# Norm steps, transposes and products of the small turned passes cut into banks and thirds

### Which function is being tuned?

```python
def _L0_attn_ref(...):            # tail
    out = out @ proj_w + proj_b
    out = _layernorm(out, ln2_g, ln2_b)
    return out

def _L0_ffn_ref(...):
    sx = jnp.einsum('bsh,ndh->bnsd', x, hl_w) + hl_b[None, :, None, :]
    ...
    hn = layernorm(mixed + resid, ln_g, ln_b)          # over 16 features of a head
    f_n = jnp.transpose(hn, (0, 2, 1, 3)).reshape(b, s, h)
    fx = f_n.reshape(b, s, nh, d)
    pm = fx == 0
    hx = jnp.where(pm, 0.0, fx @ fc1_w.T + fc1_b)
    hx = jax.nn.relu(hx)
    hx = jnp.where(pm, 0.0, hx @ fc2_w.T + fc2_b)
    hx = layernorm(hx + fx, fnorm_g, fnorm_b)
    fout = hx.reshape(b, s, h)
    fg = jax.nn.softmax(fout @ fgate_w.T, axis=-1)
    return (fout.reshape(b, s, nh, d) * fg[..., None]).reshape(b, s, h)

def _L1_attn_ref(...):            # tail
    x_attn = _layernorm(x_f32 + attn_out @ proj_w + proj_b, ln1_g, ln1_b)
    h = jax.nn.gelu(x_attn @ w1 + b1, approximate=False)
    out = _layernorm(x_attn + h @ w2 + b2, ln2_g, ln2_b)
    return out.astype(x.dtype)
```

### Which lines change?

A helper `affine_part` does the norm's last two steps (times gamma, plus beta) for a range of tiles. `TurnedPasses.vector` can be given it as `last`: it then runs those steps bank by bank and raises `source_ready` once for each bank, and `turn` waits for each bank. `by_token` raises `product` once for each of its three result banks, and `take` does VectorE's first step on the product bank by bank. In the gate stage the second layer's source is released by thirds (1, 2 and 2 banks). In the MLP stage the second product is counted after every second chunk.

```diff
--- before.py
+++ after.py
@@ -149,6 +149,17 @@
     link(dve.tensor_tensor(out, out, weight, ALU.mult))
+def affine_part(dve, link, x, gamma, beta, n=1):
+    def part(c):
+        own = x[:, c, :].rearrange("p t (n d) -> p (t n) d", n=n)
+        shape = [Q, n * (c.stop - c.start), gamma.shape[1]]
+        link(dve.tensor_tensor(own, own, wide(gamma.unsqueeze(1), shape), ALU.mult))
+        return dve.tensor_tensor(own, own, wide(beta.unsqueeze(1), shape), ALU.add)
+    return part
 def affine(dve, link, x, gamma, beta):
     link(dve.tensor_tensor(x, x, gamma, ALU.mult))
     link(dve.tensor_tensor(x, x, beta, ALU.add))
@@ -185,15 +196,25 @@
         n = Q * len(self.banks[k][1])
         eng_copy(self.srcT[0:D, 5 * Q * k:5 * Q * k + n], self.ps[0:D, k, 0:n]).then_inc(done, 1)
-    def vector(self, dve, j, meanwhile=None):
-
-        dve.sem_inc(self.source_ready, 1)
+    def vector(self, dve, j, meanwhile=None, last=None, counted=False):
+        if last is not None:
+            for k, tiles_k in self.banks:
+                last(slice(tiles_k[0], tiles_k[-1] + 1)).then_inc(self.source_ready, 1)
+        elif not counted:
+            dve.sem_inc(self.source_ready, 5)
         for k in (0, 2, 4):
             dve.wait_ge(self.turned, 5 * j + k + 1)
             self.copy(dve.tensor_copy, k, self.copied_v)
         if meanwhile is not None:
             meanwhile()
-        dve.wait_ge(self.product, j + 1)
+    def take(self, dve, j, width, step):
+        for r in range(3):
+            dve.wait_ge(self.product, 3 * j + r + 1)
+            step(self.ps[0:Q, 5 + r, 0:8 * width].rearrange("p (t n) -> p t n", t=8), slice(8 * r, 8 * r + 8), r)
     def scalar(self, act, j):
         for k in (1, 3):
@@ -201,8 +222,8 @@
             self.copy(act.copy, k, self.copied_s)
     def turn(self, pe, j, src):
-        pe.wait_ge(self.source_ready, j + 1)
         for k, tiles_k in self.banks:
+            pe.wait_ge(self.source_ready, 5 * j + k + 1)
             for n, i in enumerate(tiles_k):
                 mm = pe.transpose(self.ps[0:D, k, Q * n:Q * n + Q], src[:, i, :], self.ident[0:Q, 0:Q])
             mm.then_inc(self.turned, 1)
@@ -221,7 +242,8 @@
             for i in tiles_k:
                 mm = pe.matmul(self.ps[0:Q, 5 + i // 8, width * (i % 8):width * (i % 8) + width],
                                self.srcT[0:rows, Q * i:Q * i + Q], weight, start=True, stop=True)
-        mm.then_inc(self.product, 1)
+                if i % 8 == 7:
+                    mm.then_inc(self.product, 1)
     def result(self, width):
         return self.ps[0:Q, 5:8, 0:8 * width].rearrange("p b (t n) -> p b t n", t=8)
@@ -783,7 +805,6 @@
                 live = sg.sb("live", [Q, TT, D])
                 sta = sg.sb("st", [Q, 4, TT * 4])
                 by_head = lambda buf: buf.rearrange("p t (n d) -> p (t n) d", d=16)
-                rows_h = lambda row: wide(row.unsqueeze(1), [Q, TT * 4, 16])
                 weights = (w["l0f_fc1"][:, :], w["l0f_fc2"][:, :], w["l0f_fgate"][:, :])
                 block = sg.block()
@@ -810,17 +831,24 @@
                     rb = resid[:, :, :].rearrange("p t d -> p (t d)").unsqueeze(1)
                     link(dve.tensor_tensor(yb, yb, wide(rb, [Q, B, T * D]), ALU.add))
                     layer_norm(dve, link, by_head(xa), by_head(ya[:, :, :]), by_head(sqa[:, :, :]), sta, 1e-8)
-                    affine(dve, link, by_head(xa), rows_h(rows["l0f_g"]), rows_h(rows["l0f_b"]))
-
-                    passes.vector(dve, 0, lambda: link(dve.tensor_scalar(live[:, :, :], xa, 0.0, None, ALU.not_equal)))
-                    link(dve.scalar_tensor_tensor(in_banks(ya[:, :, :]), passes.result(D), 0.0, in_banks(live[:, :, :]),
-                                                  ALU.max, ALU.mult))
-                    passes.vector(dve, 1)
-                    link(dve.tensor_tensor(in_banks(ya[:, :, :]), passes.result(D), in_banks(live[:, :, :]), ALU.mult))
-                    link(dve.tensor_tensor(xa, xa, ya[:, :, :], ALU.add))
+                    passes.vector(dve, 0, lambda: link(dve.tensor_scalar(live[:, :, :], xa, 0.0, None, ALU.not_equal)),
+                                  affine_part(dve, link, xa, rows["l0f_g"], rows["l0f_b"], 4))
+                    def rectify(src, c, r):
+                        link(dve.scalar_tensor_tensor(ya[:, c, :], src, 0.0, live[:, c, :], ALU.max, ALU.mult))
+                        dve.sem_inc(passes.source_ready, (1, 2, 2)[r])
+                    def mask_and_add(src, c, r):
+                        link(dve.tensor_tensor(ya[:, c, :], src, live[:, c, :], ALU.mult))
+                        link(dve.tensor_tensor(xa[:, c, :], xa[:, c, :], ya[:, c, :], ALU.add))
+                    passes.take(dve, 0, D, rectify)
+                    passes.vector(dve, 1, counted=True)
+                    passes.take(dve, 1, D, mask_and_add)
                     layer_norm(dve, link, by_head(ya[:, :, :]), by_head(xa), by_head(sqa[:, :, :]), sta, 1e-8)
-                    affine(dve, link, by_head(ya[:, :, :]), rows_h(rows["l0f_fg"]), rows_h(rows["l0f_fb"]))
-                    passes.vector(dve, 2)
+                    passes.vector(dve, 2, None, affine_part(dve, link, ya[:, :, :], rows["l0f_fg"], rows["l0f_fb"], 4))
+                    dve.wait_ge(passes.product, 9)
                     link(dve.tensor_copy(in_banks(fgate[:, :, :]), passes.result(4)))
                     softmax_first(dve, link, fgate[:, :, :], sta)
                     dve.sem_inc(vector_done, 1)
@@ -1091,12 +1119,11 @@
                     link = Chain(dve, vchain)
                     passes.ones(dve, link)
                     passes.vector(dve, 0)
-                    link(dve.tensor_tensor(in_banks(ya), passes.result(D), in_banks(xa), ALU.add))
+                    passes.take(dve, 0, D, lambda src, c, r: link(dve.tensor_tensor(ya[:, c, :], src, xa[:, c, :], ALU.add)))
                     layer_norm(dve, link, xa, ya, sqa[:, :, :], sta, 1e-5)
-                    affine(dve, link, xa, over_tiles(rows["l1a_g1"]), over_tiles(rows["l1a_b1"]))
-
-                    passes.vector(dve, 1, lambda: link(dve.tensor_tensor(ya, xa, over_tiles(rows["l1a_b2"]), ALU.add)))
-                    link(dve.tensor_tensor(in_banks(ya), passes.result(D), in_banks(ya), ALU.add))
+                    passes.vector(dve, 1, lambda: link(dve.tensor_tensor(ya, xa, over_tiles(rows["l1a_b2"]), ALU.add)),
+                                  affine_part(dve, link, xa, rows["l1a_g1"], rows["l1a_b1"]))
+                    passes.take(dve, 1, D, lambda src, c, r: link(dve.tensor_tensor(ya[:, c, :], src, ya[:, c, :], ALU.add)))
                     layer_norm(dve, link, xa, ya, sqa[:, :, :], sta, 1e-5)
                     affine(dve, link, xa, over_tiles(rows["l1a_g2"]), over_tiles(rows["l1a_nb2"]))
                     link(dve.tensor_tensor(ha, ha, xa, ALU.add))
@@ -1126,7 +1153,8 @@
                             for c in range(2):
                                 mm = pe.matmul(ps[0:Q, 5 + i // 8, D * (i % 8):D * (i % 8) + D], hidden[:, c, Q * i:Q * i + Q],
                                                w["l1a_w2"][:, c, :], start=(c == 0), stop=(c == 1))
-                        return mm
+                        if n % 2 == 1:
+                            mm.then_inc(passes.product, 1)
                     for u, (n, c) in enumerate(units):
                         if u >= 4:
@@ -1135,7 +1163,7 @@
                                   passes.srcT[:, CH * Q * n:CH * Q * n + CH * Q], start=True, stop=True).then_inc(up_ready, 1)
                         if c == 1 and n >= 1:
                             down(n - 1)
-                    down(NC - 1).then_inc(passes.product, 1)
+                    down(NC - 1)
         def top_two(dve, link, values, top, index, where, hot):
@@ -1814,7 +1842,7 @@
                 @block.vector
                 def _(dve):
                     link = Chain(dve, vchain)
-                    dve.sem_inc(passes.source_ready, 1)
+                    dve.sem_inc(passes.source_ready, 5)
                     for k in (0, 2, 4):
                         dve.wait_ge(passes.turned, k + 1)
                         passes.copy(dve.tensor_copy, k, passes.copied_v)
@@ -2594,13 +2622,13 @@
                 link = Chain(dve, vchain)
                 passes.ones(dve, link)
                 passes.vector(dve, 0)
-                link(dve.tensor_copy(in_banks(ya), passes.result(D)))
+                passes.take(dve, 0, D, lambda src, c, r: link(dve.tensor_copy(ya[:, c, :], src)))
                 layer_norm(dve, link, xa, ya, sqa[:, :, :], sta, 1e-5)
                 affine(dve, link, xa, over_tiles(rows["l0a_g2"]), over_tiles(rows["l0a_b2"]))
                 link(dve.tensor_tensor(ha, ha, xa, ALU.add))
                 layer_norm(dve, link, xa, ha, sqa[:, :, :], sta, 1e-5)
                 passes.vector(dve, 1)
-                link(dve.tensor_copy(in_banks(ya), passes.result(D)))
```

(1 more changed line is left out.)

### What did one profiled run look like?

The page is one execution under the profiler, slowest core; times in us unless marked ns, Lnnn a source line. Parts: engine busy times, 40 slices in busy tenths (PEclk is TensorE's granted clock), DMA queues, the critical chain, the costliest instruction groups (busy, mean ns, idle before and its releaser), DMA issues. The chain is left out here.

```text
span 2899.5 us, 37779 instructions
## 1 busy us (share of the span) xinstructions
PE 2098.4 (72%) x14604; PEld 1410.7 (49%) x14604; DVE 1717.7 (59%) x3444; ACT 760.4 (26%) x1565; POOL 121.2 (4%) x336
## 2 busy tenths in 40 slices
PE   4676672793788888844663996975878887967938
PEld 4665660563544544444552655862334343446626
DVE  2323336636666566365347536565998898867466
ACT  1121221120344445300111431223312323122214
POOL 2000000000100100000102200000000000000000
PEclk9855665795678678555555556995555555567969
DMA  3101002000000000000000000003000000000000
GB/s 81 37 1 36 36 1 53 6 1 0 1 1 1 1 1 1 1 0 0 1 1 0 1 1 1 1 1 77 13 7 7 7 1 0 1 1 1 1 1 9
DMA packets 15478, 28.36 MB, mean 10 GB/s; under 512 B 7756, under 2 KB 13635, under 8 KB 14549
## 3 DMA queue, kind: packets, MB, share of 16 engines
q1 hardware_dynamic: 14787, 25.87, 3.4%
q0 software_dynamic: 512, 0.03, 0.0%
HBM read 22.95 MB, written 2.95 MB: 9 GB/s over the span
## 5 line engine op out<-in xcount | busy, mean ns | idle before, releaser
L2033 DVE TENSOR_REDUCE l2a_score<-ps 128x96 f32<-128x1536 f32 (+2 forms) x252 | 391.9, 1598 | 60.0 <-PE ps L1945 34.8
L1942 PE MATMUL ps<-l2a_moving,l2a_steady 60*128 60x512 bf16 x684 | 243.3, 613 | 57.5 <-ACT l2a_moving L2132 26.8
L631 ACT ACTIVATE l0f_probs_t<-ps 96x384 f32<-96x384 f32 x336 | 159.5, 489 | 176.8 <-PE ps L559 118.3
L716 DVE TENSOR_REDUCE l0f_neg_max<-ps 96x1 f32<-96x288 f32 (+4 forms) x240 | 129.4, 552 | 108.3 <-PE ps L539 100.1
L559 PE MATMUL ps<-l0f_qT,l0f_kT 99*96 99x384 bf16 x336 | 137.2, 418 | 11.5 <-DVE l0f_qT L623 9.4
L539 PE MATMUL ps<-l0f_kT,l0f_qT 96*96 96x288 bf16 (+4 forms) x448 | 141.1, 358 | 3.8 <-DVE l0f_neg_half L716 3.8
L1986 PEld LDWEIGHTS ps<-l2a_v,l2a_weightT 128*128 128x128 f32 (+3 forms) x400 | 93.4, 321 | 39.7 <-issue 32.5
L1986 PE MATMUL ps<-l2a_v,l2a_weightT 128*128 128x64 f32 (+3 forms) x400 | 109.7, 433 | 0.0
L536 PE MATMUL ps<-mask,ident 96*96 96x96 bf16 (+2 forms) x304 | 82.9, 273 | 33.8 <-DVE l0f_neg_max L716 17.6
L2097 ACT ACTIVATE l2a_powers<-l2a_best,l2a_neg_max 128x8 f32<-128x8 f32 x72 | 21.6, 301 | 311.4 <-DVE l2a_neg_max L2055 311.4
L1963 PE MATMUL ps<-pack_w,l2a_weight 128*128 128x128 f32 x200 | 62.3, 436 | 55.4 <-DVE l2a_weight L2050 47.6
(11 more groups left out here) (676 smaller groups left out, 4708.3 us busy)
## 6 DMA issues: line engine op xcount, KB each, us to landing
fno_mixw<-in_fw_mix SPq DMA_DIRECT2D x4, 2304.0 KB
txt_weights<-in_pack_up SPq DMA_DIRECT2D x2, 1294.0 KB, 12.1
l_parts<-l2p_split SPq DMA_DIRECT2D x8, 216.0 KB, 5.1
l_loose_q<-l_parts SPq DMA_DIRECT2D x24, 72.0 KB, 2.5
l_loose<-l_parts SPq DMA_DIRECT2D x8, 216.0 KB
l_loose<-in_c_sum_moving SPq DMA_DIRECT2D x1, 936.0 KB
l_loose<-in_c_sum_moving SPq DMA_DIRECT2D x1, 864.0 KB
pack_w<-in_pack_w SPq DMA_DIRECT2D x1, 752.0 KB, 4.8
```

Source lines behind the costliest of these rows:

```text
L631: act.activation(probs_t[:, j % (2 * G), :, :], ps[0:Q, 4 + j % 2, 0:E * Q].rearrange("p (e n) -> p e n", e=E), ACT.Exp).then_inc(probs_re ...
L716: dve.tensor_reduce(out, src, AX.X, ALU.max, negate=True).then_inc(reduced, 1)
L1942: mm = pe.matmul(dst, steady[rows_p, b % 2, 128 * t:128 * t + 128], moving[rows_p, b % 2, 512 * u:512 * u + 512], start=True, stop=(u < t))
L2033: dve.tensor_reduce(score[:, i % 3, R * u0:R * u1], src, AX.X, ALU.max).then_inc(reduced, 1)
```

### What were the times without the change?

| | before |
|---|---|
| median of 3 runs | 2898.81 us |
| the profiled execution's own time | 2901.32 us |
| its span | 2899.5 us |
| mean granted TensorE clock | 0.655 |
| busy: TensorE matmul / VectorE / ScalarE | 72% / 59% / 26% |

### What was expected?

VectorE and TensorE waiting for each other in three small stages was taken as the bound; savings of 3.2 + 1.2 + 4.2 + 2.1 + 1.9 = 12.6 us from 2898.8 gave 2886 us, 8 times in 10 between 2879 and 2894.

### What happened to the run time?

New time over old: 0.9935, so faster.

The kernel after takes 2876.97 us in the median of 14 runs (2864.53 to 2890.72); the kernel before, in the same comparison, takes 2897.63 us (14 runs, 2880.62 to 2909.69). The two medians differ by 20.7 us. The ratio, estimated over all runs, is 0.9935 with a 95% interval of 0.9912 to 0.9957: 19 us less, somewhere between 12 and 26. The profiled execution after has a span of 2885.5 us, 14.0 less than the 2899.5 before.

A forecast was written before the change was run, and what follows sets the result against it.

The forecast's parts named there:

- All of the change lies on the path, at the lower clock: In three small stages VectorE and TensorE alternate and wait, so all counts; TensorE clock 0.5 before and after.
- Product taken by thirds: Only 0.69 us instead of 1.75 behind the last matmul: 1.06 us, four times; 2.1 us in the gate's second pass.
- Second gate turn by thirds: Gate stage: three banks released while the product runs, so about 1.9 us of TensorE's 1.98 us wait go.
- Last norm steps by banks: Product starts after about 5.9 us, not 7.5, in gate passes one and three (1.6 saved each); MLP 1.2 saved.
- The rival: Later TensorE stretch: half a slice falling from clock 0.9 to 0.5 takes 65 us, not 36; chance of slower 0.04.

### Why was the prediction right or wrong?

The forecast was 2886 us, 12.6 us less than before, within 2879 to 2894. The kernel took 2877.0 us: faster, as forecast, but 9 us below the forecast and 2 us below the range. The ratio, 0.9935 (0.9912 to 0.9957), is a gain of 12 to 26 us, so the forecast gain stands at the lower end of what was measured.

**The main cause of the measured gain** is that TensorE and VectorE wait less for each other in three small serial stages. The first projection stage, the gate stage and the MLP stage fell from 65.2, 136.7 and 114.5 us to 63.2, 128.2 and 110.4, by 14.8 us summed over the stretches inside them, and a second profile of the kernel after gave 63.2, 128.1 and 110.4. With the norm steps by banks alone the stages were 6.6 us shorter, with the product and the gate's second turn by thirds alone 8.3; they add up.

Point by point:

- *All of the change lies on the path, at the lower clock.* Right. In the changed stages the granted clock was 0.50 to 0.52 before and after, and the stages as wholes became 14.6 us shorter, nearly all of the 14.8 saved inside them.
- *Product taken by thirds: 1.06 us each, four times, and 2.1 us in the gate's second pass.* Right: 2.0 us in the projection stage, 0.99 and 1.07 in the MLP, 2.05 in the gate.
- *Second gate turn by thirds: 1.9 us.* Nearly right: 2.17 us. Product start to turn start went from 9.82 to 7.65 us; the wait of 1.98 us is gone, and the first transpose also overlaps the end of the last matmul.
- *Last norm steps by banks: 1.6 us in each of two gate passes and 1.2 in the MLP.* This is the step that failed, and it failed in size: it gave 2.22, 2.21 and 2.12 us, 6.55 instead of 4.4. I priced ten instructions with a wait between each, about 5.1 us. The change waits only inside a pair. In the trace a multiplication or addition over 320 elements that waits for the one before starts 0.52 us after it, one that does not wait 0.41 us after, before the other has ended (0.49 us). So the ten steps took 4.50 us, and the product came after 5.28 us instead of my 5.9. The two whole-array steps had taken 3.58 us with 3.92 us of transposes and copies behind them until the product; now 4.50 us are followed by 0.78. The cut puts 0.92 us more VectorE work on the path and takes 3.14 us of transposes and copies off it. In the MLP the three copies behind them, none of which waits for the one before, took 1.67 us instead of the 1.85 that their single durations add up to: 6.32 us instead of my 7.1. There the stretch before the change was also 8.44 us long and not my 8.3. With each addition waited for and then counted by an instruction of its own, the ten steps took 5.64 us, and the gate stage was 2.3 us longer than in the whole change.

  The Trainium skill says, in *VectorE: DVE Perf Modes*, section *The DRAIN you can't avoid*, that an instruction which is not held starts earlier than the pipeline flush would let it; the 0.41 against 0.52 us agree. The same section tells of eight copies in a row that were as fast with a semaphore after each as without; here the wait costs 0.11 us an instruction, and the measurement decides.

With that term mended the sum is 14.8 us and the time 2884 us, inside my range. Of the 9.2 us between forecast and measurement it accounts for 2.2, and the kernel before, 1.2 us faster in this comparison than in the three runs that I started from, for another 1.2. The other 5.9 us I can trace to no stage, and my range was too narrow for them. Only three runs, 8 us apart, were there when I set it; the 14 runs of the kernel before span 29 us and those after 26. Stages that no kernel here changes move as much: over eight profiles the Fourier stages took 437.4 to 450.3 us, layer 0's feed-forward attention 492.6 to 508.3 and layer 1's attention over 96 tokens 192.6 to 201.9. In the last of these it is the granted TensorE clock that does it: the kernel before had a burst of the upper clock there in one execution (195.3 us, mean clock 0.53) and none in another (201.9 us, 0.50). In the Fourier stages the mean clock does not follow the length (437.4 us at 0.68, 450.3 us at 0.71), and what moves them stays open.

*The rival, that moved timing would lower the clock of a later stretch and cost up to 29 us,* seemed to have come true in the first profile after, whose attention over 96 tokens was 6.6 us longer. It had not: the kernel before showed the same 201.9 us without any edit.

What stays open is whether the change gains a few microseconds more outside the three stages. The measured gains, 19 us at first and 22 us in the repeat (ratio 0.9925, 0.9899 to 0.9952), both lie above 14.8. The kernel whose saved time was put back as dead work, which should have been as slow as before, still came out at 0.9971 (0.9941 to 1.0), while the kernel before against itself gave 0.9997 (0.9971 to 1.0022). Each interval admits what the three stages alone give, the padded kernel's only at its edge, and all three lean the same way.

The profiles can't decide it. Outside the three stages the two of before have 2583.1 and 2570.5 us and the two of after 2583.7 and 2568.3, a spread far wider than 4 us; over all eight it is 2558.7 to 2583.7.

The mean granted clock of every run says a little more. In the repeat the kernel before averages 0.653 over 29 runs and the kernel after 0.659 over 6; cutting 14.8 us at 0.50 out of the whole would raise the mean by less than 0.001. The padded kernel averages 0.661 over 12 runs, beside 0.657 over 35 of the kernel before. Among runs of one and the same kernel (a line fitted to 126 runs) 0.01 more of mean clock goes with about 10 us less time. So by this estimate about 5 us of the repeat's 22 and 4 of the padded kernel's 8 go with a higher clock somewhere in the kernel. Single runs of one kernel scatter by 0.003 to 0.007 in mean clock, and 6 and 12 of them are few, so this may be chance: that the change raises the clock elsewhere is a possible account of the surplus, and not shown.

### What carries over to other kernels?

Where two engines pass a whole array to and fro, cutting the producer's last step and the consumer's first one by the units that the other engine works in takes the wait down to one unit, and here both cuts added up. It pays as long as the other engine's work that moves off the path is longer than what the extra instructions add: here 3.14 us against 0.92 for eight more instructions. Each has a fixed cost of about 0.16 us (an estimate from 1.75 us for 1536 elements and 0.49 for 320), and part of it is hidden where the next one need not wait. Let the instruction that finishes a unit raise the count itself and wait only where data are needed: a wait and a separate count cost 0.22 us on a unit of 0.93 us. Price such a gain from the lengths of the stages in the trace, and take the range for the whole from many runs, not from three.

### What did the runs show of the hardware?

- A VectorE instruction of 96x320 elements lasts 0.49 us; the next starts 0.52 us after its start if it waits for it, and 0.41 us after if not. A wait followed by a semaphore increment as an instruction of its own makes it 0.63 us, so the increment adds 0.11 us.
- The same program on the same inputs gets bursts of the upper TensorE clock in different places. One of them raised the mean clock of a stretch of 20 us to 0.84, let TensorE do 169 matmuls in it instead of 127 and shortened the stage by 6.6 us; one on a gate stage saved 3.0 us and one on the MLP's product 3.1. Layer 2's attention, at a granted clock of 0.50 throughout, took 569.2 or 569.3 us in all eight profiles.
